# Attention scores of a small vision tower: q and k kept in fp32 slots of 32 columns in place of bf16 parts

## The edit

q and k are no longer split. Each head's 16 fp32 columns lie in a slot of 32, and four slots are turned at once by an fp32 transpose, so that a head stands on a row group of 32 of the array. The score matmul is fp32, of 16 rows (17 with the row of the maximum), at its head's row group (`tile_position`); the two heads of a step alternate. ScalarE makes all copies of turned heads. The negated maxima are turned in slots of their own, and VectorE adds them into the extra row. There is one x buffer, loaded by halves, and the loop holds one image per trip. The ORDER lists change with it.

```diff
 ORDER = {
     "pe": """
-2t0 5a0 5a1 2t1 2t2 5a2 5a3 2t3 2t4 1p0 2t5 1p1 4t0 4t1 5e0 5a4 5a5 4t2 4t3 2a0 5e1 2a1 5g 2a2 4t4 4t5 2a3
-2e0 2a4 5n 2a5 4b0 3x 4b1 2e1 4b2 3g 5m 2g 4b3 4b4 5o 3d 4b5 2n 3q0 3v0 4u0 4u1 3q1 2m 3v1 0p 4u2 2o
+5a0 5a1 2t0 5a2 2t1 5a3 1p0 1p1 5e0 4t0 5a4 4t1 5a5 2t2 2a0 5e1 2a1 5g 2a2 4t2 2a3 2e0 2a4 5n 2a5 4b0 2e1 3x 4b1
+4b2 3g 5m 2g 4b3 4b4 5o 3d 4b5 2n 3q0 4u0 3v0 3q1 4u1 2m 3v1 2o 0p
...
     "vec": """
-2t1 2t3 2t5 4t1 1s 4t3 1f 4t5 3l 5n 4b0 4b1 4b2 3g 4b3 4b4 4b5 5o 4k 2n 0q 1w 0r 1z 0p 3w 2o 3z
+1s 1f 3l 5n 4b0 4b1 4b2 3g 4b3 4b4 4b5 2n 4k 0q 5o 4u0 0r 4u1 0p 2o
...
-        x_rows = [sb(f"x_rows{k}", [ROWS, 2 * TOK, PATCH]) for k in range(2)]
+        x_rows = sb("x_rows", [ROWS, 2 * TOK, PATCH])
...
-        split = [sb(f"split{k}", [HALF, 2, 2, HEADS, PARTS * HD], BF16) for k in range(2)]
-        heads = [sb(f"heads{k}", [128, HEADS, 2, TOK], BF16) for k in range(2)]
+        qk_slots = [sb(f"qk_slots{k}", [HALF, 2, 2, HEADS, SLOT]) for k in range(2)]
+        qkT = [sb(f"qkT{k}", [128, QUADS, 2, TOK]) for k in range(2)]
+        max_slots = sb("max_slots", [HALF, 2, HEADS, SLOT])
...
-            with eng.Fori(0, (last - first) // 2) as pair:
-                for odd in range(2):
-                    emit(pair * 2 + (first + odd), (first + odd) % 2, range(1, STAGES + 1), True)
+            with eng.Fori(STAGES, BATCH - 1) as i:
+                emit(i, range(1, STAGES + 1), True)
...
+                if name in ("0q", "0r"):
+                    half = int(name == "0r")
+                    sp.wait_ge(rows_summed, 2 * b - 1 + half)
+                    load_x(b, half)
...
+            def copy_turned(k, b, g):
+                act.wait_ge(turned[k], QUADS * b + g + 1)
+                qkT_free(act, k, b, g)
+                nc.scalar.copy(qkT[k][:, g].rearrange("p a t -> p (a t)"), bank(T0 + g % 2)[:, 0:2 * TOK]
+                               ).then_inc(qkT_ready[k], 1)
...
-                for h in range(2):
-                    for a in range(2):
-                        for s in range(2):
-                            at = (2 * h + a) * TOK + s * HALF
-                            mm = nc.tensor.transpose(to[:, at:at + HALF], split[k][:, 1 - a, s, 2 * u + h, :],
-                                                     ident16[0:HALF, 0:HALF])
+                for a in range(2):
+                    for s in range(2):
+                        at = a * TOK + s * HALF
+                        mm = nc.tensor.transpose(bank(T0 + g % 2)[:, at:at + HALF],
+                                                 qk_slots[k][:, a, s, 4 * g:4 * g + 4].rearrange("p h c -> p (h c)"),
+                                                 ident[0:HALF, 0:HALF])
...
-                for h in range(2):
-                    for s in range(2):
-                        hd = heads[k][:, 2 * p + h]
+                for s in range(2):
+                    for h in range(2):
+                        at = 32 * (2 * (p % 2) + h)
+                        hd = qkT[k][at:at + rows, p // 2]
                         mm = nc.tensor.matmul(bank(S0 + 2 * (p % 2) + h)[0:HALF, s * TOK:s * TOK + TOK],
                                               hd[:, lhs, s * HALF:s * HALF + HALF], hd[:, 1 - lhs, :],
-                                              start=True, stop=True)
+                                              start=True, stop=True, tile_position=(at, 0))
...
-            def split_qk(k, b):
...
-            def repeat_parts(k, b):
...
-            def copy_heads(k, b, u):
...
+                if part == "u":
+
+                    dve.wait_ge(max_turned, 2 * b + n + 1)
+                    quads = slice(0, 2) if n == 0 else slice(2, QUADS)
+                    width = quads.stop - quads.start
+                    nc.vector.tensor_tensor(
+                        qkT[1][:, quads, 0], qkT[1][:, quads, 0],
+                        bank(T0 + n)[:, 0:width * TOK].rearrange("p (g t) -> p g t", g=width), ALU.add
+                        ).then_inc(max_placed, 1)
```

More of the change, by code:

```diff
@@ L39 @@
 PAIRS, QUADS = HEADS // 2, HEADS // 4
-PARTS = 8
-Q_PART = (0, 1, 2, 0, 1, 0)
-K_PART = (0, 1, 0, 1, 0, 2)
+SLOT = 32
 POOL_SLOTS = ((0, 0), (12, 1), (32, 2), (64, 0), (76, 1), (96, 0))
@@ L50 @@
 RSQRT_GUESS = 0x5F3759DF
-ACT_COPIES = (0, 2, 4)
 ORDER = {
     "pe": """
-2t0 5a0 5a1 2t1 2t2 5a2 5a3 2t3 2t4 1p0 2t5 1p1 4t0 4t1 5e0 5a4 5a5 4t2 4t3 2a0 5e1 2a1 5g 2a2 4t4 4t5 2a3
-2e0 2a4 5n 2a5 4b0 3x 4b1 2e1 4b2 3g 5m 2g 4b3 4b4 5o 3d 4b5 2n 3q0 3v0 4u0 4u1 3q1 2m 3v1 0p 4u2 2o
+5a0 5a1 2t0 5a2 2t1 5a3 1p0 1p1 5e0 4t0 5a4 4t1 5a5 2t2 2a0 5e1 2a1 5g 2a2 4t2 2a3 2e0 2a4 5n 2a5 4b0 2e1 3x 4b1
+4b2 3g 5m 2g 4b3 4b4 5o 3d 4b5 2n 3q0 4u0 3v0 3q1 4u1 2m 3v1 2o 0p
 """.split(),
     "act": """
-2t0 5a0 5a1 2t2 5a2 5a3 2t4 1p0 1p1 4t0 5a4 5a5 4t2 2a0 2a1 5g 2a2 4t4 2a3 2a4 2a5 3x 3g 5m 2g 3d 1c 3q0 3v0
-4u0 4u1 3q1 2m 3v1 3c 4u2
+5a0 5a1 2t0 2t1 5a2 5a3 1p0 1p1 4t0 5a4 5a5 2t2 2a0 4t1 2a1 5g 2a2 4t2 2a3 2a4 2a5 3x 3g 5m 2g 3d 2m 3q0 3v0 3q1
+3v1
 """.split(),
     "vec": """
-2t1 2t3 2t5 4t1 1s 4t3 1f 4t5 3l 5n 4b0 4b1 4b2 3g 4b3 4b4 4b5 5o 4k 2n 0q 1w 0r 1z 0p 3w 2o 3z
+1s 1f 3l 5n 4b0 4b1 4b2 3g 4b3 4b4 4b5 2n 4k 0q 5o 4u0 0r 4u1 0p 2o
 """.split(),
     "pool": """
-2r 2v 5r 5v 4r 4v 1h 1y 3x 3y
+5r 4r 2r 2v 3x 5v 4v 1h
 """.split(),
     "sync": """
-0q 5o
+0q 0r 5o
 """.split(),
@@ L137, in build @@
         ident = sb("ident", [128, 128])
-        ident16 = sb("ident16", [128, 128], BF16)
         pool_sel = sb("pool_sel", [ROWS, 2, 128])
@@ L165, in build @@
         pooled = sb("pooled", [128, TOK], BF16)
-        qk_flat = [sb(f"qk_flat{k}", [HALF, 2, 2, EMBED]) for k in range(2)]
-        qk_rest = [sb(f"qk_rest{k}", [HALF, 2, 2, EMBED]) for k in range(2)]
-        split = [sb(f"split{k}", [HALF, 2, 2, HEADS, PARTS * HD], BF16) for k in range(2)]
-        heads = [sb(f"heads{k}", [128, HEADS, 2, TOK], BF16) for k in range(2)]
[L173 to L177, removed]
+        qk_flat = sb("qk_flat", [HALF, 2, 2, EMBED])
+        qk_slots = [sb(f"qk_slots{k}", [HALF, 2, 2, HEADS, SLOT]) for k in range(2)]
+        qkT = [sb(f"qkT{k}", [128, QUADS, 2, TOK]) for k in range(2)]
+        max_slots = sb("max_slots", [HALF, 2, HEADS, SLOT])
+        nat_qkv = sb("nat_qkv", [96, 6, EMBED])
+        nat_qkv2 = sb("nat_qkv2", [96, 6, EMBED])
+        nat_proj = sb("nat_proj", [96, 2, 2, EMBED])
         values = [sb(f"values{k}", [128, 2, HEADS, 32]) for k in range(2)]
@@ L222, in build @@
         smax = sb("smax", [HALF, HEADS, 2])
-        smax_rest = sb("smax_rest", [HALF, 2, HEADS])
-        max_parts = sb("max_parts", [HALF, 2, HEADS, 32], BF16)
         result = sb("result", [HALF, 2, EMBED])
@@ L239, in build @@
         zeroed = sem("zeroed")
-        x_loaded = [sem(f"x_loaded{k}") for k in range(2)]
+        x_loaded = [sem(f"x_loaded{half}") for half in range(2)]
         rows_summed = sem("rows_summed")
@@ L248, in build @@
         scaled = sem("scaled")
[L249 to L253, removed]
         turned = [sem(f"turned{k}") for k in range(2)]
@@ L277, in build @@
         max_scored = sem("max_scored")
-        max_parts_ready = sem("max_parts_ready")
+        max_ready = sem("max_ready")
         max_turned = sem("max_turned")
@@ L281, in build @@
         stored = sem("stored")
-        heads_act = [sem(f"heads_act{k}") for k in range(2)]
-        heads_vec = [sem(f"heads_vec{k}") for k in range(2)]
+        qkT_ready = [sem(f"qkT_ready{k}") for k in range(2)]
         exped = [sem(f"exped{k}") for k in range(2)]
@@ L299, in build @@
         three_steps = Chain(sem("three_steps"), 6)
-        four_steps = Chain(sem("four_steps"), 3)
         five_steps = Chain(sem("five_steps"), 1)
@@ L309, in build, with qkT_free, iterations, emit @@
         block = ctx.enter_context(nc.Block())
[L311 to L318, removed]
+        def qkT_free(eng, k, b, g):
             if not (isinstance(b, int) and b == 0):
-                eng.wait_ge(scored[k], PAIRS * (b - 1) + u + 1)
-        def iterations(eng, order, steps, banks=(), first=STAGES, last=BATCH - 1):
-            def emit(i, odd, stages, pool):
+                eng.wait_ge(scored[k], PAIRS * (b - 1) + 2 * g + 2)
+        def iterations(eng, order, steps, banks=()):
+            def emit(i, stages, pool):
                 for bank_ in banks:
@@ L330, in emit @@
                         if pool:
-                            steps(name, i, i + 1, (odd + 1) % 2)
+                            steps(name, i, i + 1)
                     elif int(name[0]) in stages:
[L333 to L337, removed]
-            with eng.Fori(0, (last - first) // 2) as pair:
-                for odd in range(2):
-                    emit(pair * 2 + (first + odd), (first + odd) % 2, range(1, STAGES + 1), True)
@@ L341, in iterations @@
-            for i in range(last, BATCH + STAGES - 1):
-                emit(i, i % 2, range(max(1, i - BATCH + 2), STAGES + 1), i < BATCH - 1)
```

(178 more changed lines are left out.)

## The program it belongs to

```python
h = einsum('bcij,ce->bije', x.reshape(64, 12, 14, 16, 14, 16).sum(axis=(3, 5)), channel_weights)  # 196 tokens, 192 wide
# first attention, 12 heads of 16, on layernorm(h)
q, k, v = split(layernorm(h) @ Wqkv1.T)
q, k = head_layernorm(q) * 0.25, head_layernorm(k)
h = h + softmax(q @ k.T) @ v @ Wproj1.T
# second attention on z = layernorm(h); top 2 of 8 experts add low-rank terms to q, k and v
q, k, v = split(z @ Wqkv2.T + b + sum_over_top2(gate * 2 * (z @ A.T) @ B.T))
out = h + softmax(q @ k.T * 0.25) @ v @ Wproj2.T + bproj
```

## The kernel as it stood

| what | value |
|---|---|
| median of 3 runs | 2942.01 us (2911.89 to 2971.43) |
| profiled execution, time / span | 2925.12 us / 2923.1 us |
| TensorE (PE) busy | 2389.6 us (82%) |
| weight load (PEld) busy | 1829.9 us (63%) |
| VectorE (DVE) busy | 2456.8 us (84%) |
| ScalarE (ACT) busy | 1553.0 us (53%) |
| GpSimd (POOL) busy | 703.8 us (24%) |
| DMA queue of x, share of 16 engines' span | 49.6% |
| chain that ended last, by engine | DVE 58%, PE 27%, issue 10%, ACT 3% |
| mean granted TensorE clock | 0.879 |

### Profiler output for the unedited kernel

One profiled execution on the slowest core, in us unless ns is written; L12 is line 12 of the kernel. 1 busy time (PEld: TensorE's weight loads), 2 busy tenths in 40 slices (PEclk: granted clock), 3 DMA queues, 4 the chain that ended last, 5 costly groups with the idle time before them and its releaser, 6 DMA issues.

```text
span 2923.1 us, 68267 instructions
## 1 busy us (share of the span) xinstructions
PE 2389.6 (82%) x23734; PEld 1829.9 (63%) x23734; DVE 2456.8 (84%) x5257; ACT 1553.0 (53%) x2689; POOL 703.8 (24%) x780
## 2 busy tenths in 40 slices
PE   2688888888888788888888888888688888888886
PEld 1466666666666566666666666666566666666665
DVE  7687988888888788888888898898788888888874
ACT  0355555455556455555555555556455455556553
POOL 1122222222222212222222222222212212222220
PEclk9898998899899799888998898899788898899898
DMA  9745446445536536546546545645546446536000
GB/s 125 81 52 69 53 54 68 57 50 68 63 45 67 71 38 68 60 47 68 61 50 64 65 51 60 69 47 60 59 48 68 57 50 68 63 44 68 5 5 7
DMA packets 204422, 166.30 MB, mean 57 GB/s; under 512 B 18006, under 2 KB 204366, under 8 KB 204366
## 3 DMA queue, kind: packets, MB, share of 16 engines
q1 hardware_dynamic: 204366, 165.49, 49.6%
HBM read 155.81 MB, written 9.63 MB: 57 GB/s over the span
## 4 chain that ended last, share of the span: by engine, by line
DVE 58%; PE 27%; issue 10%; ACT 3%; SPq 1%; DVEq 1%; DMA 0%; ACTq 0%
DVE row_sums L861 15%; DVE smax L1047 7%; PE psum L763 6%; PE psum L613 6%; DVE split L891 5%; DVE split L889 4%; PE psum L650 4%; PE psum L635 4%; DVE x L1012 3%; PE psum L664 3%; DVE heads L897 2%; DVE qk_rest L880 2%; PE psum L738 2%; DVE nt L916 1%; DVE nt L917 1%
## 5 line engine op out<-in xcount | busy, mean ns | idle before, releaser
L635 PE MATMUL psum<-heads 128*98 128x196 bf16 x4608 | 618.9, 270 | 42.7 <-issue 16.9
L479 ACT ACTIVATE probs<-psum 98x784 f32<-98x784 f32 x768 | 612.6, 844 | 76.9 <-PE psum L635 71.6
L463 POOL TENSOR_TENSOR split<-qk_rest,split 98x384 bf16<-98x384 f32 x256 | 234.2, 935 | 1438.5 <-DVE split L882 1438.5
L635 PEld LDWEIGHTS psum<-heads 128*98 128x98 bf16 x4608 | 444.5, 136 | 209.8 <-issue 139.1
L613 PE MATMUL psum<-ident,split 98*128 98x98 bf16 x6144 | 435.3, 234 | 156.4 <-DVE heads L897 131.1
L613 PEld LDWEIGHTS psum<-ident,split 98*128 98x128 bf16 x6144 | 387.9, 114 | 228.2 <-DVE heads L897 164.8
L491 ACT COPY heads<-psum 128x784 bf16<-128x784 bf16 x384 | 318.8, 830 | 318.6 <-PE psum L613 318.6
L861 DVE TENSOR_REDUCE row_sums<-x_rows 96x196 f32<-96x3136 f32 x128 | 436.0, 3407 | 0.0
L897 DVE COPY heads<-psum 128x784 bf16<-128x784 bf16 x384 | 216.6, 564 | 233.3 <-PE psum L613 218.4
L1047 DVE TENSOR_REDUCE smax<-psum 98x4 f32<-98x784 f32 x384 | 360.8, 968 | 29.9 <-PE psum L635 29.5
L650 PE MATMUL psum<-probs,values 128*32 128x196 f32 x6144 | 352.0, 348 | 3.5 <-issue 2.8
(11 more groups left out here) (141 smaller groups left out, 3360.0 us busy)
## 6 DMA issues: line engine op xcount, KB each, us to landing
x_rows<-in_x_dram SPq DMA_DIRECT2D x768, 196.0 KB, 10.2
out_dram<-result SPq DMA_DIRECT2D x64, 147.0 KB
heads<-n_L_attn_qkv_weight_dram SPq DMA_DIRECT2D x1, 432.0 KB, 4.0
heads<-in_L_ffn_W_qkv_dram SPq DMA_DIRECT2D x1, 432.0 KB, 5.8
nat_b<-in_L_ffn_B_lora_dram SPq DMA_DIRECT2D x6, 48.0 KB, 4.3
heads<-_L_attn_proj_weight_dram SPq DMA_DIRECT2D x1, 144.0 KB, 4.1
heads<-in_L_ffn_W_proj_dram SPq DMA_DIRECT2D x1, 144.0 KB, 4.2
nat_a<-in_L_ffn_A_dram SPq DMA_DIRECT2D x1, 96.0 KB, 5.6
```

The source lines that it names most:

```text
L479: nc.scalar.activation(probs[k][0:HALF, g % 2, 2 * (p % 2):2 * (p % 2) + 2, :], src, ACT.Exp, scale=SCALE).then_inc(exped[k], 1)
L635: mm = nc.tensor.matmul(bank(S0 + 2 * (p % 2) + h)[0:HALF, s * TOK:s * TOK + TOK], hd[:, lhs, s * HALF:s * HALF + HALF], hd[:, 1 - lhs, :] ...
```

## Expected

TensorE was to bound the kernel: 37.3 - 9.7 - 6.8 + 3.0 + 17 = 41 us per image, less about 1, plus 2 to 3 idle, gives 42.5; 64 x 42.5 = 2720 us, range 2500 to 3020.

## Measured

Change in run time: +22.2%.

The changed kernel takes 3582.76 us (median of 4 runs, 3578.88 to 3586.7) against 2940.17 us (median of 4). The ratio is 1.2225, 95% interval 1.2137 to 1.2312; it is taken from the single runs, without one run of the kernel before (2971.43 us) that lay over 1.5% above its fastest, and so is not quite the quotient of the two medians. The changed kernel is slower by 22%, and the profiled execution spans 3583.6 us, or 56.0 us per image.

What follows compares the result with a forecast made beforehand.

Steps and rivals of the forecast that it cites:

- The step that failed: TensorE's new work, priced from times in the kernel before: 37.3 - 9.7 - 6.8 + 3.0 + 17 = 41 us per image.
- the new scores: 72 fp32 score matmuls on TensorE: 36 pairs, overlapping on two row groups, at about 0.47 us, 17 us per image.
- idle vanishes: TensorE: less about 1 us per image for the turns of the maxima and a better clock where idle vanishes.
- the turns: 24 fp32 turns on TensorE replace the bf16 turns (6.8 us per image) at about 4.0/32 us each, 3.0 us.
- the rest: TensorE's other work per image: what 37.3 us leaves once bf16 scores (9.7 us) and bf16 turns (6.8 us) go.
- The sum itself: TensorE at 41 us per image, less about 1 us, plus idle: 42.5 us per image, 2720 us for 64.
- TensorE idled: TensorE's idle time, 8.4 us per image before, falls to 2 to 3 us with VectorE lighter.
- The strongest way to slower: Row groups do not overlap: 72 x 0.49 = 35 us, TensorE about 58 us per image, some 3750 us; slower overall 0.28.
- VectorE: VectorE loses copies and subtractions, falls from 38.4 to some 27 us per image and no longer sets the period.
- The x buffer: The one x buffer should not set the period: a half can load during nearly a whole period.
- loop: The trip of the loop, now one image long, adds little.

## Afterwards

### Why the prediction was wrong

The forecast was 2720 us, faster than before; the kernel took 3582.76 us, 22% slower than before. The main cause is TensorE's clock: score matmuls on 16 or 17 of the array's 128 rows let the granted clock fall from 0.879 to 0.629, and with it every other matmul of the kernel. With 32 rows per score matmul instead, the added ones zeros but for the row of the maximum, and nothing else altered, the clock was 0.956 and the kernel took 2615.67 us, which is 967 us less than with 16 and 0.890 of the time before.

- **The step that failed** is the one that priced the new scores, and all that was left, at the clock of before, and added that the clock would get better where idle vanishes. Idle did vanish (TensorE was busy for 96% of the span), and the clock fell all the same. TensorE needed 3448.7/64 = 53.9 us per image where about 40 had been forecast: the scores took 20.7 us in place of 17, the turns 4.9 in place of 3.0, and the rest, which the change hardly touches, 53.9 - 20.7 - 4.9 = 28.3 us in place of about 20. A score step of two heads (four matmuls) took 0.93 us at the full clock and 1.63 us at half, and the gathers, which the change does not touch, went from 348 to 532 ns each. The kernel showed that busy time alone does not hold the clock: with the scores on all 128 rows, TensorE was as busy (95%), had more to do and ran at 0.989, and the kernel took 3151.55 us. The kernel before, with two thirds of its bf16 score matmuls cut to 16 rows and nothing else changed, fell to a clock of 0.829 and was slower by a factor of 1.064 (1.057 to 1.070).
- **The sum itself** came out roughly once the clock held: it put TensorE at 41 us per image, less a microsecond, and the period at 42.5 us. At 32 rows TensorE was busy for 2376.4/64 = 37.1 us and the period was 2613.9/64 = 40.8 us. Part of that nearness is luck, as errors partly cancel: the scores took less than forecast, the turns more, and TensorE idled 3.7 us per image where 2 to 3 had been left. The scores had been put at 36 pairs of 0.47 us, 17 us; they took 879.0/64 = 13.7 us, for a step took 0.84 us where 0.94 had been assumed, and steps that followed each other directly overlapped on all four row groups (two in 0.86 us). The fp32 turns were put at 3.0 us and took 226.9/64 = 3.5 us, and the rest, put at about 20 us, took 37.1 - 13.7 - 3.5 = 19.9 us.
- **The strongest way to slower** was named as row groups that do not overlap, at 3750 us. The time came out near that, but not for that reason: two heads on two row groups took 0.84 us for four matmuls, where four matmuls of 128 rows one after the other took 2.67/2 = 1.33 us. That rival was priced too high as well: it put 72 matmuls one after the other at 35 us per image, from 0.49 us for one. With every score matmul on all 128 rows, and so no overlap, they took 1699.3/64 = 26.6 us at a clock of 0.989, about 0.33 us for one in a row of them, and that kernel took 3151.55 us.
- **VectorE** was forecast at some 27 us per image and off the path: it took 26.5 us and made 6% of the chain. With 32 rows per score matmul, where the period is shorter, it took 26.9 us and made 27%. **The x buffer**, now single, was expected to cost nothing: VectorE waited 2.7 us for x in the whole run, and 2.2 us with 32 rows per score matmul. The shorter **loop** was not tried alone, and what it costs is not shown: "issue" was 10% of the chain before, 2% after, and 13% with 32 rows.

The Trainium skill, TensorE: Matmul & The Clock Gate, section "Why this matters for your kernels", asks that TensorE be kept continuously busy for the full clock. The traces here agree only in part: in the changed kernel TensorE was busy for all of the 16 us from 1104 to 1120 us, over half of it with score matmuls on 16 or 17 rows, and ran at 0.50 throughout; with 32 rows per score matmul a busy stretch of the same kinds of steps ran at 1.00. The same page, section "Part 3: Packing small matmuls — row/col tiling", says that matmuls on separate row groups run at the same time and gives a measured speedup of 3.07 for four of 32 rows and 512 columns. The overlap is seen here too, with 196 columns and against matmuls on all 128 rows one after the other: 1.33/0.84 = 1.6 for two row groups and 2.67/0.86 = 3.1 for four.

What stays open: by which measure of rows the clock is granted. 16 (17 with the row of the maximum), 32 and 128 rows were tried, and only in these mixes with the rest of the work. As 32 rows are also a whole row group and 16 half of one, no run tells the number of rows from whether the group is filled.

### What to carry to other kernels

A matmul that uses few of the array's rows costs more than its own time, because it can take the clock from every matmul around it: look at the granted clock beside busy time, and compare an instruction that the change does not touch. Where a small contraction stands in a padded slot, give the matmul the whole slot: the rows of zeros cost no time of their own here (a step took 0.91 us on 32 rows and 0.93 us on 16 or 17, both at the full clock), and they kept the clock (0.956 against 0.629). Price a new TensorE stage at both clock levels before trusting a forecast in which it becomes the bottleneck.

### What the runs showed of the hardware that was not expected

- The granted clock can stay at 1.2 GHz on an engine that is busy without a break (0.50 for the 16 us from 1104 to 1120 us of the changed kernel), and rows that are addressed keep it up even where they hold zeros (0.956 with 32 rows per score matmul, 0.629 with 16 or 17).
- Eight fp32 score matmuls of 32 rows on four row groups took 0.86 us, and four on two groups 0.84 us, so a second pair of heads was nearly free when it followed directly.
- One fp32 matmul of 196 columns took about 0.84/2 = 0.42 us at its row group, where the next on the same group follows, and 2.67/8 = 0.33 us on the whole array, in kernels whose mean clocks were 0.956 and 0.989.
